# A two-layer graph network: pairs of groups projected in their second group, and x1 rows read five groups behind

### What is the reference?

```python
# layer 0: a relation's matrix for each of 16 edge types, of 8 bases
W = einsum('rb,bio->rio', w_comp, weight)
msg = einsum('ni,rio->rno', x, W)[etypes, src]
x1 = layernorm(x + segment_sum(msg, dst) + h_bias)
# layer 1: mean of the neighbours' rows, and the node's own
deg = maximum(segment_sum(ones, dst), 1)
agg = segment_sum(x1[src], dst)
out = layernorm(x1 + x1 @ W_self + b_self + agg / deg[:, None] @ W_neigh)
```

### Which lines change?

`BEHIND`, the number of groups between the last one that a quad needs and the first that may read its x1, goes from 6 to 5, which moves every step of `front(g)` one group ahead until it reaches its limit of 20. A pair is projected at the end of its own odd group and no longer in the even group after it; its additions, and the quad's staging, turning and normalising, move one group ahead in the programs of VectorE, ScalarE and TensorE. The four turnings of loops move to groups 1, 3, 5 and 7. At the end of layer 1 quad 23 is turned right after the sums of group 206, ahead of that group's products.

```diff
--- before.py
+++ after.py
@@ -38,7 +38,7 @@
 QUAD = TPH * P
 SHIFT = 3 * QUAD
 PLAIN = 24
-BEHIND = 6
+BEHIND = 5
 FRONT = 20
 DRIFT = 200
 LARGE = 16
@@ -1035,19 +1035,22 @@
             def last_pair(k):
                 return (done_at(k) - 1) // 2
 
-            staged_at = {2 * last_pair(k) + 2: k for k in range(all_quads)}
-            turned_at = {2 * last_pair(k) + 3: k for k in range(all_quads)}
+            def closed_at(k):
+                return 2 * last_pair(k) + (2 if k < last_quad else 3)
+
+            staged_at = {closed_at(k) - 1: k for k in range(all_quads)}
+            turned_at = {closed_at(k): k for k in range(all_quads)}
             out_at = dict(turned_at)
-            cleared_at = {2 * last_pair(k) + 5: k for k in range(all_quads)}
+            cleared_at = {closed_at(k) + 2: k for k in range(all_quads)}
             assert last_pair(last_quad - 1) == pairs - 2
-            loops_at = {(1, 3, 7, 9)[k]: k for k in range(len(quads))}
+            loops_at = {(1, 3, 5, 7)[k]: k for k in range(len(quads))}
 
 
             banks = [ybank[0], ybank[1], tps[1][:, :, :].rearrange("p t e -> p (t e)")]
             users = []
             bank_of, held_by = {}, {}
             for g in range(groups + 8):
-                for use in (([("pair", g // 2)] if g < groups and g % 2 == 0 else []) + ([("quad", turned_at[g])] if g in turned_at else [])
+                for use in (([("quad", turned_at[g])] if g in turned_at else []) + ([("pair", g // 2)] if g < groups and g % 2 == 0 else [])
                             + ([("loops", loops_at[g])] if g in loops_at else [])
                             + ([("single", g)] if g == last_group else [])):
                     bank_of[use] = len(users) % len(banks)
@@ -1435,10 +1438,8 @@
                             nc.scalar.copy(loops_b[:, q * P:(q + m) * P], loops_in[loops_at[g]][:, 0:m, :]).then_inc(s_loopc, 1)
                         if g in staged_at:
                             stage_quad(staged_at[g])
-                        normed = last_quad - 1 if g == last_group else staged_at.get(g, last_quad - 1)
-                        if g == last_group or normed != last_quad - 1:
-                            roots_of(n1, normed)
-                            normalise_quad(n1, normed)
+                            roots_of(n1, staged_at[g])
+                            normalise_quad(n1, staged_at[g])
                         if g in cleared_at:
                             clear_quad(cleared_at[g])
 
@@ -1621,9 +1622,9 @@
                     nc.vector.memset(mem[:, nodes_p:nodes_p + 2 * SHIFT], 0.0).then_inc(marked, 1)
                     dve.wait_ge(marked, 1)
                     for g in range(groups + 6):
-                        if g % 2 and 3 <= g < groups:
-                            add_sums(g - 3)
+                        if g % 2 == 0 and 2 <= g < groups:
                             add_sums(g - 2)
+                            add_sums(g - 1)
                         if groups <= g < groups + 2:
                             add_sums(g - 2)
                         if g % HALF == 1 and g // HALF + 1 < 2 * bodies:
@@ -1933,19 +1934,17 @@
                         if g in turned_at:
                             turn_quad(turned_at[g])
                         sum_group(g)
-                        if g % 2 == 0 and g:
-                            project_pair(g // 2 - 1)
                         early_sums(g)
                         if g % 2:
                             count_pair(g // 2)
+                            project_pair(g // 2)
                         if g in loops_at:
                             turn_loops(loops_at[g])
 
-                    project_pair(pairs - 2)
                     sum_group(last_group - 1)
+                    turn_quad(last_quad - 1)
                     early_sums(last_group - 1)
                     finish_group(last_group - 1)
-                    turn_quad(last_quad - 1)
                     sum_group(last_group)
                     early_sums(last_group)
                     finish_group(last_group)
```

### Where does the old version spend its time?

One profiled execution on the slowest core, in us unless ns is written; L12 is line 12 of the kernel. 1 busy time (PEld: TensorE's weight loads), 2 busy tenths in 40 slices (PEclk: granted clock), 3 DMA queues, 4 the chain that ended last, 5 costly groups with the idle time before them and its releaser, 6 DMA issues.

```text
span 3279.7 us, 35612 instructions
## 1 busy us (share of the span) xinstructions
PE 2004.6 (61%) x12511; PEld 1950.5 (59%) x12511; DVE 1382.7 (42%) x3552; ACT 317.4 (10%) x572; POOL 2453.1 (75%) x2590
## 2 busy tenths in 40 slices
PE   2756776767766777767767777545444544454444
PEld 2656676767766777767767667544444444444444
DVE  6433333333323333333333333245666776666344
ACT  2111111011101111111111111100000000000011
POOL 7777777777777777777777777677777777777775
PEclk9877777777777777777777777755566666666667
DMA  4934444344444444444444443322222222222232
GB/s 120 320 107 115 123 121 122 108 122 121 124 122 121 122 121 122 121 121 122 121 123 123 119 118 110 90 53 63 63 62 63 73 62 63 72 63 72 73 96 73
DMA packets 256798, 346.90 MB, mean 106 GB/s; under 512 B 46888, under 2 KB 188765, under 8 KB 256614
## 3 DMA queue, kind: packets, MB, share of 16 engines
q0 software_dynamic: 106000, 265.39, 29.1%
q1 hardware_dynamic: 150614, 79.18, 8.2%
HBM read 313.37 MB, written 43.86 MB: 109 GB/s over the span
## 4 chain that ended last, share of the span: by engine, by line
POOL 70%; issue 23%; PE 5%; DMA 2%; DVE 1%; ACT 0%; DVEq 0%; POOLq 0%; ACTq 0%
POOL rows L1374 39%; POOL rows L1388 26%; POOL rows L1370 4%; PE zps L1886 2%; POOL rows L435 2%; DMA rows<-x_x_rows,src_t 1%; PE yps L1913 1%; PE yps L1898 0%; PE tps L1898 0%; PE tps L1913 0%; DMA rows<-in_x_dram,src_t 0%; ACT xout L1403 0%; PE zps L2008 0%; DVE acc L1593 0%; DVE xout L1475 0%
## 5 line engine op out<-in xcount | busy, mean ns | idle before, releaser
L1374 POOL DMA_INDIRECT rows<-x_x_rows,src_t x1469 | 1393.2, 948 | 447.5 <-issue 442.6
L1886 PE MATMUL zps<-acc,rows 128*128 128x168 f32 x3322 | 796.6, 417 | 545.6 <-DMA rows<-x_x_rows,src_t 496.9
L1886 PEld LDWEIGHTS zps<-acc,rows 128*128 128x128 f32 x3322 | 739.6, 275 | 566.4 <-issue 558.5
L1388 POOL DMA_INDIRECT rows<-x_rows,picked_mem x725 | 687.1, 948 | 221.0 <-issue 221.0
L2008 PE MATMUL zps<-acc,rows 128*128 128x128 f32 x1450 | 331.1, 421 | 463.6 <-DMA rows<-x_rows,picked_mem 440.0
L2008 PEld LDWEIGHTS zps<-acc,rows 128*128 128x128 f32 x1450 | 309.9, 325 | 476.0 <-issue 443.5
L1593 DVE TENSOR_TENSOR acc<-acc,yps 128x63 f32 (+1 forms) x535 | 117.2, 219 | 777.9 <-PE yps L1913 696.1
L1571 DVE TENSOR_TENSOR acc<-oh,tps 128x1344 f32<-128x1344 f32 x208 | 323.3, 1554 | 140.6 <-PE tps L1877 117.8
L1430 ACT COPY acc<-zps 128x672 f32<-128x672 f32 x208 | 149.0, 717 | 1581.3 <-PE zps L1886 1574.3
L1593 DVE TENSOR_TENSOR acc<-acc,tps 128x63 f32 (+1 forms) x296 | 64.6, 218 | 433.3 <-PE tps L1913 387.3
L1388 POOL DMA_INDIRECT rows<-x_rows,src_t x192 | 181.3, 944 | 74.7 <-issue 58.2
(11 more groups left out here) (257 smaller groups left out, 1658.6 us busy)
## 6 DMA issues: line engine op xcount, KB each, us to landing
rows<-x_x_rows,src_t POOLq DMA_INDIRECT x1469, 2.8
acc<-in_edge_type_dram SPq DMA_DIRECT2D x207, 64.0 KB
rows<-x_rows,picked_mem POOLq DMA_INDIRECT x725, 2.5
x_x_rows<-in_x_dram SPq DMA_DIRECT2D x20, 576.0 KB
x_x_rows<-zrow SPq DMA_DIRECT2D x20, 576.0 KB
xin<-in_x_dram SPq DMA_DIRECT2D x24, 256.0 KB
x_rows<-xout SPq DMA_DIRECT2D x24, 256.0 KB
out_dram<-xout SPq DMA_DIRECT2D x24, 256.0 KB
```

The lines of the kernel that those rows point to most:

```text
L1374: gather = pool.indirect_dma_start(out=wide_rows[:, g % WIDE_SLOTS, c, :], out_offset=None, in_=table, in_offset=bass.IndirectOffsetOnAxis ...
L1388: pool.indirect_dma_start(out=rows[:, j % SLOTS, c, :], out_offset=None, in_=x1_rows[0:n_nodes, :], in_offset=bass.IndirectOffsetOnAxis(ap ...
L1886: last = nc.tensor.matmul(zwins[g % 2][:, c // HALF, c % HALF // 2], slot_rows(g, c), a[:, g % 4, c], start=(c % 2 == 0), stop=(c % 2 == 1 ...
```

### How fast was the old version?

| what | before |
|---|---|
| measured, median of 3 | 3283.19 us |
| profiled execution, its own time | 3282.53 us |
| its span | 3279.7 us |
| GpSimd busy | 2453.1 us (75%) |
| TensorE busy | 2004.6 us (61%) |
| VectorE busy | 1382.7 us (42%) |
| ScalarE busy | 317.4 us (10%) |
| gathers of layer 1, L1370 and L1374 | 144 and 1469, mean 958 and 948 ns |
| gathers of layer 2, L1388 | 192 and 725, mean 944 and 948 ns |
| GpSimd's waits for TensorE at L1374 | 3.0 and 1.8 us in total |
| the chain that ended last | GpSimd 70%, issue 23%, TensorE 5%, DMA 2%, VectorE 1% |

### Did it help?

The kernel needs nearly the same time, 0.13% less.

The changed kernel takes 3278.45 us (median of 40 runs, 3276.32 to 3282.33) against 3283.49 us for the kernel before in the same comparison (40 runs, 3280.27 to 3286.31). The ratio is 0.9987, with a 95% interval of 0.9982 to 0.9992: 2.6 to 5.9 us less. It is faster, but by half of the 9.5 us that were forecast, and outside the range of 3270.5 to 3277.

A forecast was written before the change was run, and what follows sets the result against it. The prediction took GpSimd's stream of row gathers to bound the kernel. It summed 7.5 us (six gathers), 0.8 us (layer 1's end) and 1.2 us (kernel's end) to 9.5 us less: 3273.7 us, range 3270.5 to 3277.

The forecast's parts named there:

- What bounds the kernel: Around the change: GpSimd's stream of row gathers, 832 in 1040 us in layer 2's stretch, 1.25 us each.
- the six gathers: Layer 2: late columns of the twelve units sum to 719 instead of 725, saving 7.5 us, all on the path.
- No wait for stores in layer 1: Layer 1: projection about 8 us earlier, gathers needing the store 10 us earlier; slack of roughly ten us stays.
- The strongest way to the slower side: Layer 1: late stores, GpSimd waits 1 us at some 18 steps, about 3292 us; chance of slower 0.04.
- with quad 23 out of the way about 0.8 us go: Layer 1's end: additions of groups 206 and 207 no longer behind quad 23 on VectorE, saving about 0.8 us.
- The kernel's end: Last group has four columns instead of two; work before it begins about 2.5 us earlier, saving 1.2 us.

### Why was the prediction half right: the gathers were saved, and ScalarE's order gave much of it back?

The forecast was 3273.7 us, 9.5 us less than before and between 3270.5 and 3277; the change took 3278.45 us, 5.0 us less.

**What bounds the kernel, and the six gathers: right.** The forecast was that GpSimd's stream of gathers is the path, and that six columns fewer are worth 7.5 us at 1.25 us each. From the first to the last gather of layer 2 it took 1146.60 us before and 1139.14 us after, 7.46 us less; with only the constant changed, in the kernel before, it took 1139.62 us.

**No wait for stores in layer 1: right, and the earlier projection was not needed for it.** The forecast balanced a projection about 8 us earlier against gathers 10 us earlier. In the trace a quad's last store in layer 1 was issued 3.7 to 9.4 us earlier than before (21 quads, median 7.3), and the changed kernel shows no wait for a store there. But neither does the kernel before with nothing but the constant changed to 5, which takes 3272.11 us: at three gathers its store came last, within the 0.3 us that every gather has behind it anyway. The strongest way to the slower side that was named, 1 us of waiting at each of 18 steps, did not occur.

**The end of layer 1, "with quad 23 out of the way about 0.8 us go": wrong, and this is the step that failed.** The forecast was that the additions of the last two groups come a little sooner once quad 23 no longer stands between them. Instead GpSimd's wait for the last store of x1 grew from 16.5 to 24.4 us. The main cause of the missing gain is ScalarE's program: the change puts the roots and the normalising of quad 23 ahead of the copy of group 206's sums, so the copy waits for quad 23's turn and statistics and comes 7.52 us after the sums began, not 2.55. The kernel before had kept that quad's normalising until the last group's turn, behind the copies. With the normalising alone put back behind the copy of group 206, the kernel took 3272.57 us (0.9965 of the kernel before, interval 0.9952 to 0.9979) and the wait was 15.6 us, and the clock stayed at full speed; with the new order alone, and x1 read six groups behind as before, it took 3290.49 us, against 3284.29 us for the kernel before. The forecast followed TensorE's and VectorE's order there and did not read ScalarE's, although the diff shows the condition that went. The 0.8 us themselves are real: the last additions, which began 1.38 us behind their products before, begin 0.49 us behind them both in the change and with ScalarE's order mended, 0.89 us less, and in the latter the wait is 1.0 us shorter than before (15.55 against 16.53). With that order mended the rest of the reordering costs nothing that these runs can show: 3272.57 us against 3272.11 with the constant alone.

The Trainium skill, "PSUM — Partial Sum Buffer", section "Engine vs sequencer instructions", says that ScalarE's queue is strictly first in, first out. The trace agrees: the copy's input was ready when the sums of 206 ended at 2092.38 us, and it began at 2097.38 us, behind the quad.

**What the late copy cost, in pieces.** From the start of layer 1's last gather to the sums of group 207 it took 3.66 us before (2091.99 to 2095.65) and 8.39 us after (2093.25 to 2101.64), 4.73 us more, of which 1.73 are the products of group 206 at half clock (3.71 against 1.98). From there to the end of the products of 207 it took 4.53 and 8.54 us, 4.01 more, at half clock. The last additions followed 0.49 us after those products, not 1.38, which gives back 0.89. The sum is 4.73 + 4.01 - 0.89 = 7.85 us, the wait's growth. TensorE was at the full 2.4 GHz up to its 3.58 us stop; while it stood the mean grant was 0.69, and in the 12.1 us behind it 0.50, which is the 1.2 GHz level, though it was busy for 12.05 of them. So 5.7 us of the growth are the half clock's (1.73 + 4.01); the other 2.1 are the late copy's own 3.0 (4.73 - 1.73) less the 0.89. Two other executions with the copy as late bear this out: one with the new order and x1 read six groups behind ran 3.3 us longer than before in these stretches and waited 21.9 us, one with twenty transposes put into TensorE's stop ran 1.8 us longer and waited 20.4 us; less what these stretches took longer the wait is 18.5 to 18.6 us in all three, against 16.53 before.

The Trainium skill, "TensorE: Matmul & The Clock Gate", section "HAM oscillation — how this bites in real kernels", tells of a wait between bursts of work that lets the clock fall, so that the next burst starts slow. The trace agrees: 3.71 us behind the 3.58 us stop for products that took 1.98 us without it.

**The kernel's end: right in sign and about right in size.** 1.2 us were counted for a last group of four columns instead of two. From the last gather's start to the end it took 23.63 us before and 20.77 after; in the three other kernels with 719 late columns it took 22.59, 22.37 and 22.57, so 1.0 to 1.3 us is the usual gain.

**The sum.** Between the two traces the gathers give -7.46 us, the tail -2.86, the wait +7.86, and layer 1's last gather starts 1.26 us later: -1.20 us, the difference of the spans. That start lay between 2091.99 and 2094.97 us in six traces, 1.7 us apart for the change and for the same kernel with the quad's normalising put back, which do not differ up to there; its cause was not tried. The medians give 5.0 us. The profiled execution of the change lay above its own median, and how long the half clock lasts differs from one execution to another, so a usual run probably loses less than 7.9 us; by the ratios of the change and of the kernel with the normalising put back the loss is 0.0022, about 7 us, known only roughly as they come from two comparisons. Without the late copy the forecast of 9.5 us lies within what was measured: 0.9965 is 11.5 us, interval 6.9 to 15.8.

### What carries over to other kernels?

When a stage is moved ahead, read the new order on every engine that takes part in it, and above all on the helper whose load looks like nothing: ScalarE, busy for 10% of the span, held up the bottleneck by standing in a dependent chain ahead of a copy that was ready. In the steady stretch of layer 1 the new order cost GpSimd no wait; look at the places where the stream ends and the next stage waits for the last result. And change the constant that gives the gain by itself first: the reordering that came with it was not needed, and by itself it made the kernel 3.6 to 9.5 us slower.

### What did the runs show of the hardware?

One stop of 3.58 us ahead of dependent work cost more through the clock than by its length: everything in the next 12.1 us ran at a grant of 0.50, 5.8 us more for the same matrix products (3.71 + 3.08 + 2.16 + 3.65 against 1.98 + 1.66 + 1.19 + 1.97). How long the slow stretch lasts differs from run to run: with the same order and the same stop (3.57 us) another execution was back at full clock for the products of 207 (a mean grant of 1.00 from 2105.5 to 2107.6 us), 1.97 us. Not every stop let the clock fall: in the kernel before, TensorE stood for 3.36 us ahead of the sums of group 206, and the grant was 1.00 in the stop and in the 11.6 us behind it. With twenty transposes that nobody reads, 2.38 us of them in the stop, the mean grant was still 1.00 from 2095.3 to 2099.0 us, but it was 0.55 from 2102.0 to 2104.5, and the sums behind the products that followed the 1.35 us left of the stop took 3.08 us and not 1.66. Whether the rest of the stop or the kind of the filling work let the clock fall is open: matrix products in place of the transposes were not tried.
